# Moving a batch's normalisation, transposes and value projections between units of an attention pipeline

## The chip, the cores and the metric

One core of one Trainium2 chip runs the whole kernel. The metric is the device time of one execution in microseconds (us), the median of three runs.

## The reference

The input x has 4 batches of 512 tokens with 512 channels. A modulation vector per batch, `silu(c) @ wmod`, gives shifts, scales and gates. Then:

```
h = layernorm(x) * (1 + ca) + sa
q, k, v = h @ Wq.T + bq, h @ Wk.T + bk, h @ Wv.T + bv      # 32 heads of 16 channels
att = softmax(causal(q k^T / 4));  o = att v;  x = x + ga * (o @ Wo.T + bo)
h = layernorm(x) * (1 + cb) + sb
x = x + gb * (h @ W_base.T + b_base + LoRA mixture of the 4 active experts)
```

All of it is float32 in and out. The kernel keeps float32 accuracy by splitting each operand of a projection into a high and a low part (`HT[0]`, `HT[1]` for h; `WQ`, `WK`, `WV` likewise) and adding three products.

## The kernel before, in words

**Phase A** is attention, phase B everything after it. Phase A works in units: unit u is eight heads of one batch, so a batch has four units (`o` counts them from the loop's batch `b`, and `o % 4` is the place in the batch). There are 16 units, 0 to 15, and a start-up unit -1. The text calls units 0, 4, 8 and 12 the opening units of their batches, and 1, 5, 9 and 13 the second ones.

A unit has 12 slots (`k`). In each slot TensorE (PE) computes, for each half of the heads, a block of scores of the next unit for the row maximum (L368) and a block of scores of this unit (L384). VectorE (DVE) reduces the first kind to row maxima (L640), ScalarE (ACT) takes the exponential of the second (L590), and GpSimd (POOL) zeroes the upper triangle every third slot (L754). In slots 1, 3, 7 and 9 PE multiplies exponentials with V (`pe_pv`, L424) and transposes results (L435). At slots 1 and 7 the maxima of six slots are transposed (L407), copied by ACT (L581) and sent as extra rows of QS by a DMA of the sync queue SP (`sp_max_rows`, L823); the scores of slots 6 and 0 wait for them. L581 thus runs once at slot 1 and once at slot 7 of each unit, and marks half units in the trace. The text calls slot 1 to slot 7 the first half of a unit and slot 7 to the next slot 1 the second.

Everything else is put between these blocks by an order written out by hand:

- Projections run in pairs of 24 steps on the two 64-row halves of PE: a V pair (`("v", (vh, tt))`: head half vh, two token blocks; L449) or a Q and a K projection of one later unit (L445). `pair_groups` says in which slots of a unit the steps run. Before, every unit has one V pair in slots 4, 5 and 6: units 0 and 1 of a batch do the second heads (vh = 1) of their own batch, units 2 and 3 the first heads of the next one. The Q/K pair runs in slots 8 to 14 (slots 12 and 14 are slots 0 and 2 of the next unit); in the second unit of a batch in slots 10, 11, 12 and 14, and that pair is the first that needs the next batch's h.
- `singles_at` puts the four transposes of the next batch's normalised x (`("x", kt)`, L463) into slots 7, 8, 8 and 9 of the second unit. Each is followed, one slot later, by ACT's modulation into HF (L567), DVE's cast to the high part (L681) and POOL's subtraction for the low part (L766). HF has two buffers, so the third modulation waits for the first subtraction.
- The layer norm of the next batch runs in the second unit too: statistics (`dve_stats`, L690) in slots 0 and 1, two each, the aggregate (L695, L697) in slot 1, the inverse root on POOL (`pool_rstd`, L761), and the normalisation (`dve_xhat`, L702) in slots 3 to 6.
- SP loads that x (`sp_load_x`, L838, 1 MB into XH) in slot 8 of the opening unit. SP also copies Q and K to their head rows (`sp_heads`, L816, twelve DMAs for a pair), stores attention output (L832), and in slots 8 to 11 of unit 12 issues four gathers of LoRA weights (`sp_gather_expert`, L1305 to L1309). Its program is executed strictly in order. In slot 0 of unit 0 it copies the Q and K of unit 2, and in slot 1 it sends the maxima of unit 0's second half.

The projections of a pair share two PSUM banks, `PJ`; `s_pjf` counts how often each was emptied, `s_pj` how many projections are done, and `fill_base` numbers them.

Of the kernel before, what the change touches and what calls it, by code (L numbers as in the profile page):

```python
# [79 lines left out]
def pair_groups(o, last):  # L80


    if o < -1:
        return []
    if o < 0:
        return [((("v", (0, 0)), ("v", (0, 1))), 2, spread([(1, 0), (2, 0)])),
                ((("v", (0, 2)), ("v", (0, 3))), 4, spread([(4, 0), (5, 0)])),
                ((("q", 2), ("k", 2)), 6, spread([(8, 0), (9, 0), (10, 0), (11, 0)]))]
    u = o % FT
    if last and u > 1:  # L90
        return []
    vh, tt = ((1, 0), (1, 2), (0, 0), (0, 2))[u]
    groups = [((("v", (vh, tt)), ("v", (vh, tt + 1))), 0, spread([(k, h) for k in (4, 5, 6) for h in range(2)]))]
    if not (last and u):
        f = (u + 3) % FT
        slots = (10, 11, 12, 14) if u == 1 else (8, 10, 11, 12, 14)
        groups.append(((("q", f), ("k", f)), 6 if u == 1 else 2, spread([(k, h) for k in slots for h in range(2)])))
    return groups


def pair_number(kinds, o):

    kind, arg = kinds[0]
    if o < 0:
        return 2 if kind == "q" else arg[1] // 2
    return 3 + 2 * o + (kind == "q")


def singles_at(o, k, last):

    if o == -1 and k == 0:
        return [("q", 1, 0), ("k", 1, 1)]
    if o % FT == 1 and not last and o >= 0:
        return {7: [("x", 0, 2)], 8: [("x", 1, 3), ("x", 2, 4)], 9: [("x", 3, 5)]}.get(k, [])
    if last and o >= 2:
        return {5: [("m", 2 * o - 2, 0)], 6: [("m", 2 * o - 1, 1)]}.get(k, [])
    return []
# [60 lines left out]
def at(b, per_batch, offset):  # L178

    return b * per_batch + offset  # L180


def adaln_block_kernel(nc, x, WqT, WkT, WvT, bqkv_cols, WoT, bo, WbT, b_base, loraAT, loraBT, bias_prior, active,
# [9 lines left out]
    with ctx:  # L193
# [218 lines left out]
        def pe_pv(pe, b, g, blocks):  # L412

            f, gi = (g // 2) % 4, g % 2
            if 0 in blocks:
                bb = g // 8
                pe.wait_ge(s_mask, at(b, 16, 2 * g + 2))
                pe.wait_ge(s_oe, at(b, 8, g))
                for n in range(2):
                    pe.wait_ge(s_pjf[n], at(b, 10, 10 * bb + (FILLS_0 - 2) // 2 + (0 if f < 2 else 4)))  # L420
            for i in blocks:
                for h4 in range(4):
                    head = 8 * f + 4 * (h4 // 2) + 2 * gi + h4 % 2
                    mm = nc.tensor.matmul(PO[32 * h4:32 * h4 + VW, 128 * i:L], V[:, i, head, :],  # L424
                                          PR[:, gi, h4, BLK_OFF[i]:BLK_OFF[i] + L - 128 * i],
                                          start=(i == 0), stop=(i == PV_ORDER[-1]))
            if PV_ORDER[-1] in blocks:
                mm.then_inc(s_pv, 1)
# [276 lines left out]
        def dve_slot(dve, b, o, k, last=False):  # L705
# [30 lines left out]
                dve_gate(dve, k // 9)  # L736
            if final and k == 1:
                dve_step(dve, ("A", 0))
            if o == 1 and k < 2 and not last:
                for tt in range(2):  # L740
                    dve_stats(dve, b, 1, 2 * k + tt)
                if k == 1:
                    dve_aggregate(dve, b, 1)
            if o == 1 and 0 <= k - 3 < QB and not last:
                dve_xhat(dve, b, 1, k - 3)


        def pool_mask(pool, b, o, k):
# [21 lines left out]
        def pool_slot(pool, b, o, k, last=False):  # L770
# [13 lines left out]
                pool_residual(pool, 0, 0)  # L784
            if final and k == 10:
                pool_step(pool, ("W", 0, 0))
            if o == 1 and k == 2 and not last:
                pool_rstd(pool, b, 1)
            part = SLOTS * (o - 2) + k - 5
            if last and 0 <= part < 8:  # L790
                w, kt = part // 4, part % 4
# [48 lines left out]
        def sp_slot(sp, b, o, k, last=False):  # L840
# [3 lines left out]
                sp_max_rows(sp, b, 2 * o + 1)  # L844
            if k == 7 and not final:
                sp_max_rows(sp, b, 2 * o + 2)
            for kind, arg, fill, oo in ended(o, k, last):
                if kind in "qk":
                    sp_heads(sp, b, kind, unit_of(oo, arg), fill, "sync" if oo < 0 and arg < 2 else "all")
            if k == 11 and not first:  # L850
                sp_store_ao(sp, b, o - 1)
            if (o, k) == (0, 8) and not last:
                sp.wait_ge(s_pj, at(b, FILLS_B, FILLS_0 - 8))
                sp_load_x(sp, b, 1)
            if last and o == 0 and 0 <= k - 8 < E_ACT:
                sp_gather_expert(sp, k - 8)
            if last and o == 1 and k >= 8:
                kt = k - 8
                sp.wait_ge(s_pj, fill_base(0, True) + 2 + FILLS_B * b)
                sp.dma_start(wm_late[:, kt, :], wmod[kt * 128:(kt + 1) * 128, 2 * D:4 * D]).then_inc(s_wml[kt], 16)  # L860
            if last and o == 2 and k in (0, 1, 3, 4):
                part = (0, 1, None, 2, 3)[k]
# [663 lines left out]
        def _(sp):  # L1526
# [73 lines left out]
```

## Time and profile before

| | |
|---|---|
| median of 3 runs | 603.36 us (600.97 to 605.73) |
| the profiled execution | 599.21 us, span 597.5 us |
| mean granted clock of TensorE | 0.954 of full speed |
| PE busy | 527.2 us, 88% |
| DVE busy | 454.5 us, 76% |
| ACT busy | 304.6 us, 51% |
| POOL busy | 173.7 us, 29% |

Busy times are of one profiled execution, and the share is of the span. PE's is modelled, as matmuls are pipelined: a PE that is busy all the time need not run at its peak. All times of the trace count from the start of the span.

### The profile page before, as it was taken

To read this page: it belongs to the slowest core of one execution; us is meant where nothing else is said; L and a number is where in the kernel's file an instruction comes from. 1 tells how busy PE (TensorE), PEld (TensorE's weight loads), DVE (VectorE), ACT (ScalarE), POOL (GpSimd) and SP (SyncE) were. 2 spreads that over 40 slices of the span, in tenths; PEclk is the share of its full clock that TensorE was granted. 3 is DMA by queue.
4 is the path that set the end of the run, shared out by engine and by line. 5 is a ranking of instruction groups with operands and counts; after the bars stand their busy time and mean duration, and the time that the engine had idled before them with its cause. 6 is when DMAs were issued, how large, how long until landed. Compare 5 with 4: busy or idle time off the path is not lost. (4 is left out here: it accounts for less than half of the span.)

```text
span 597.5 us, 12682 instructions
## 1 busy us (share of the span) xinstructions
PE 527.2 (88%) x4532; PEld 370.4 (62%) x4532; DVE 454.5 (76%) x1492; ACT 304.6 (51%) x607; POOL 173.7 (29%) x342
## 2 busy tenths in 40 slices
PE   0757859889999889999988999997989989999996
PEld 0446556556766557667656666674444677787884
DVE  4536837978988888889796888886763788779764
ACT  1330326657766566676665766764667232314040
POOL 2211011352222243222225222213382643223200
PEclk9996969999999899999998999999879999899999
DMA  7686262728459472674862637639884453414011
GB/s 213 218 106 96 41 79 73 94 35 114 66 77 114 110 99 39 89 103 68 155 83 45 94 62 100 93 46 160 302 286 163 65 152 51 138 26 133 26 70 72
DMA packets 47576, 62.08 MB, mean 104 GB/s; under 512 B 8248, under 2 KB 23928, under 8 KB 47514
## 3 DMA queue, kind: packets, MB, share of 16 engines
q1 hardware_dynamic: 47130, 60.22, 51.6%
q0 software_dynamic: 384, 1.05, 1.3%
q8 instruction: 37, 0.61, 0.5%
q14 instruction: 25, 0.20, 0.2%
HBM read 26.91 MB, written 8.66 MB: 60 GB/s over the span
## 5 line engine op out<-in xcount | busy, mean ns | idle before, releaser
L640 DVE CUSTOM_DVE_ANT_0 bank<-bank,tri 128x512 f32<-128x512 f32 (+3 forms) x512 | 240.7, 512 | 57.4 <-PE bank L368 53.6
L590 ACT ACTIVATE PR<-bank 128x512 f32<-128x512 f32 (+1 forms) x384 | 194.0, 528 | 86.8 <-PE bank L384 82.0
L754 POOL TENSOR_SCALAR_AFFINE_SELECT PR<-PR 128x256 f32<-128x256 f32 x256 | 95.1, 407 | 286.7 <-ACT PR L590 286.7
L368 PE MATMUL bank<-KS,QS 48*128 48x512 f32 (+3 forms) x512 | 144.1, 340 | 20.8 <-DVE MB L640 10.3
L384 PE MATMUL bank<-QS,KS 50*128 50x512 f32 (+3 forms) x512 | 140.0, 356 | 14.2 <-ACT PR L590 7.1
L445 PE MATMUL bank<-HT,WQ 64*128 64x512 f32 (+1 forms) x360 | 108.8, 407 | 7.4 <-issue 3.6
L368 PEld LDWEIGHTS bank<-KS,QS 48*128 48x128 f32 x512 | 88.9, 192 | 41.4 <-issue 18.0
L445 PE MATMUL bank<-HT,WK 64*128 64x512 f32 (+1 forms) x360 | 107.8, 406 | 0.5 <-DVE WK L1462 0.5
L384 PEld LDWEIGHTS bank<-QS,KS 50*128 50x128 f32 x512 | 83.4, 192 | 30.7 <-ACT PR L590 17.5
L424 PE MATMUL bank<-PR,V 128*17 128x512 f32 (+3 forms) x1024 | 86.1, 457 | 0.0
L449 PE MATMUL bank<-WV,HT 64*128 64x256 f32 x768 | 69.9, 302 | 2.3 <-DVE QE L676 1.2
L445 PEld LDWEIGHTS bank<-HT,WQ 64*128 64x128 f32 (+1 forms) x360 | 60.5, 189 | 18.2 <-issue 5.9
L640 DVE DVE_READ_ACCUMULATOR2_ANT MB<- 128x1 f32 x512 | 71.4, 139 | 0.0
L449 PEld LDWEIGHTS bank<-WV,HT 64*128 64x128 f32 x768 | 60.5, 200 | 7.9 <-issue 3.2
L445 PEld LDWEIGHTS bank<-HT,WK 64*128 64x128 f32 (+1 forms) x360 | 60.8, 190 | 3.4 <-DVE WK L1462 0.9
L424 PEld LDWEIGHTS bank<-PR,V 128*17 128x17 f32 x1024 | 24.3, 99 | 51.6 <-issue 47.9
L987 PE MATMUL bank<-WB,H 128*128 128x512 f32 x192 | 48.6, 404 | 0.0
L987 PE MATMUL bank<-WO,AT 128*128 128x512 f32 x192 | 46.4, 395 | 0.0
L987 PEld LDWEIGHTS bank<-WB,H 128*128 128x128 f32 x192 | 36.2, 193 | 7.5
L987 PEld LDWEIGHTS bank<-WO,AT 128*128 128x128 f32 x192 | 35.4, 188 | 7.6 <-issue 0.4
L596 ACT ACTIVATE OE<-bank 128x512 f32<-128x512 f32 x32 | 19.1, 598 | 29.4 <-PE bank L435 20.7
L1298 POOL TENSOR_TENSOR X<-X,GBO 128x512 f32<-128x512 f32 x16 | 21.7, 1364 | 17.1 <-DMA X<-in_x 16.9
(131 smaller groups left out, 539.8 us busy)
## 6 DMA issues: line engine op xcount, KB each, us to landing
QS<-QE SPq DMA_DIRECT2D x92, 128.0 KB, 4.7
KS<-KE SPq DMA_DIRECT2D x92, 128.0 KB, 6.5
ao_dram<-AO SPq DMA_DIRECT2D x16, 256.0 KB, 3.4
wm_late<-in_wmod SPq DMA_DIRECT2D x8, 512.0 KB, 7.1
AON<-ao_dram SPq DMA_DIRECT2D x4, 1024.0 KB, 8.6
X<-in_x SPq DMA_DIRECT2D x16, 256.0 KB, 7.0
out<-T SPq DMA_DIRECT2D x16, 256.0 KB, 2.0
XH<-in_x SPq DMA_DIRECT2D x3, 1024.0 KB, 8.2
```

The costliest lines, as they stand in the source:

```text
L368: mm = nc.tensor.matmul(MX[ring_bank[entry]][:, off:off + n], QS[rows(h, 48), f, j, qb * 128:(qb + 1) * 128], KS[rows(h, 48), f, j, 0:n], ...
L384: mm = nc.tensor.matmul(ST[h][:, off:off + n], KS[rows(h, 50), f, j, i * 128:(i + 1) * 128], QS[rows(h, 50), f, j, 128 * i:L], start=True, ...
L424: mm = nc.tensor.matmul(PO[32 * h4:32 * h4 + VW, 128 * i:L], V[:, i, head, :], PR[:, gi, h4, BLK_OFF[i]:BLK_OFF[i] + L - 128 * i], start=( ...
L445: return nc.tensor.matmul(dst[:, :], W[wi][tile, kt, arg * 128:(arg + 1) * 128], HT[hi][tile, kt, :], start=start, stop=stop)
L449: return nc.tensor.matmul(dst[:, 0:256], HT[hi][tile, kt, tt * 128:(tt + 1) * 128], WV[wi][tile, kt, vh * 256:(vh + 1) * 256], start=start ...
L590: nc.scalar.activation(PR[:, gi, 2 * h + jj, FILL_OFF[s]:FILL_OFF[s] + n], ST[h][:, 0:n], ACT.Exp, scale=HD ** -0.5).then_inc(s_ex[h], 1)
L596: nc.scalar.activation(OE[:, :], PO[:, :], ACT.Copy).then_inc(s_oe, 1)
L640: last = nc.vector.tensor_tensor_reduce(out=bank_[:, off:off + n], in0=bank_[:, off:off + n], in1=tri[:, L - n:L], scale=1.0, scalar=NEG, ...
L754: last = nc.gpsimd.affine_select(out=part, in_=part, compare_op=ALU.is_ge, fill=0.0, base=0, pattern=[[0, 2], [1, 128]], channel_multiplie ...
L987: mm = nc.tensor.matmul(dst[:, :], act_parts[hi][:, kt, tt * 128:(tt + 1) * 128], w_parts[wi][:, kt, :], start=(kt == 0 and n == 0), stop= ...
L1298: nc.gpsimd.tensor_tensor(X1[:, n % 2, tt, :], X1[:, n % 2, tt, :], GBO[:, :], ALU.add).then_inc(s_xb, 1)
```

## The change

Six things are changed. (1) SP loads the x of batch 1 in the prologue and that of batches 2 and 3 in slot 8 of units 1 and 5, three units earlier than before. (2) The layer norm of batches 2 and 3 is spread: one statistics instruction in slots 2 and 8 of units 2, 3 (6, 7), one normalisation in slots 2, 5, 8, 11 of unit 4 (8). For batch 1 it is in slots 0, 2, 3, 5 (statistics) and 8, 9, 11, 0 (normalisation) of units 0 and 1. (3) The four transposes run in slots 3 and 5 of the second unit, two each. (4) Both V pairs of a batch's second heads run in its opening unit, in slots 4, 5 and 6, 8; its Q/K pair begins in slot 10; the second unit has no V pair, and its Q/K pair begins in slot 8. (5) The four gathers run in slot 8 of units 8, 9, 10, 11. (6) In unit 0 SP's copies of the Q and K of unit 2 are issued in slot 1, after the maxima instead of before. The arithmetic is the same.

```diff
+V_PAIRS = (((1, 0, (4, 5)), (1, 2, (6, 8))), (), ((0, 0, (4, 5, 6)),), ((0, 2, (4, 5, 6)),))
+X_SLOTS = {3: ((0, 0), (1, 1)), 5: ((2, 2), (3, 3))}
+NORM_FIRST = ((0, 0), (0, 2), (0, 3), (0, 5), (0, 8), (0, 9), (0, 11), (1, 0))
+NORM_LATER = ((-6, 2), (-6, 8), (-5, 2), (-5, 8), (-4, 2), (-4, 5), (-4, 8), (-4, 11))
+GATHER_UNITS = (8, 9, 10, 11)
-UNIT_FILLS = ((0, 4, 12, 16), (0, 4, 6, 8))
+UNIT_FILLS = ((0, 6, 12, 16), (0, 6, 6, 8))
...
-    if last and u > 1:
+    if last and u:
         return []
-    vh, tt = ((1, 0), (1, 2), (0, 0), (0, 2))[u]
-    groups = [((("v", (vh, tt)), ("v", (vh, tt + 1))), 0, spread([(k, h) for k in (4, 5, 6) for h in range(2)]))]
-    if not (last and u):
-        f = (u + 3) % FT
-        slots = (10, 11, 12, 14) if u == 1 else (8, 10, 11, 12, 14)
-        groups.append(((("q", f), ("k", f)), 6 if u == 1 else 2, spread([(k, h) for k in slots for h in range(2)])))
+    groups = []
+    for n, (vh, tt, slots) in enumerate(V_PAIRS[u]):
+        groups.append(((("v", (vh, tt)), ("v", (vh, tt + 1))), 2 * n, spread([(k, h) for k in slots for h in range(2)])))
+    f = (u + 3) % FT
+    slots = (8, 10, 11, 12, 14) if u else (10, 11, 12, 14)
+    groups.append(((("q", f), ("k", f)), 4 if u < 2 else 2, spread([(k, h) for k in slots for h in range(2)])))
     return groups
...
+def norm_at(b, o, k):
+    u, ops = 4 * b + o, []
+    for n in range(1, B):
+        at_ = NORM_FIRST if n == 1 else tuple((4 * n + uu, kk) for uu, kk in NORM_LATER)
+        for tt in range(QB):
+            if at_[tt] == (u, k):
+                ops.append(("stats", n, tt))
+        if at_[QB - 1] == (u, k):
+            ops.append(("aggregate", n, 0))
+        for tt in range(QB):
+            if at_[QB + tt] == (u, k):
+                ops.append(("xhat", n, tt))
+    return ops
...
     if o % FT == 1 and not last and o >= 0:
-        return {7: [("x", 0, 2)], 8: [("x", 1, 3), ("x", 2, 4)], 9: [("x", 3, 5)]}.get(k, [])
+        return [("x", kt, offset) for kt, offset in X_SLOTS.get(k, ())]
...
-            if o == 1 and k < 2 and not last:
-                for tt in range(2):
-                    dve_stats(dve, b, 1, 2 * k + tt)
-                if k == 1:
-                    dve_aggregate(dve, b, 1)
-            if o == 1 and 0 <= k - 3 < QB and not last:
-                dve_xhat(dve, b, 1, k - 3)
+            for op, n, tt in norm_at(b, o, k):
+                if op == "stats":
+                    dve_stats(dve, n, 0, tt)
...
-            for kind, arg, fill, oo in ended(o, k, last):
+            early = [] if 4 * b + o == 0 and k == 0 else ended(0, 0, last) if 4 * b + o == 0 and k == 1 else []
+            for kind, arg, fill, oo in early + (ended(o, k, last) if 4 * b + o or k else []):
...
-            if (o, k) == (0, 8) and not last:
-                sp.wait_ge(s_pj, at(b, FILLS_B, FILLS_0 - 8))
-                sp_load_x(sp, b, 1)
-            if last and o == 0 and 0 <= k - 8 < E_ACT:
-                sp_gather_expert(sp, k - 8)
+            if (o % FT, k) == (1, 8) and o > 0 and b + o // FT + 2 < B:
+                sp.wait_ge(s_pj, fill_base(o, last) + 4 + FILLS_B * b)
+                sp_load_x(sp, b + o // FT, 2)
+            if 4 * b + o in GATHER_UNITS and k == 8:
+                sp_gather_expert(sp, GATHER_UNITS.index(4 * b + o))
...
             for n in range(5):
                 sp_weights(n)
+            sp.wait_ge(s_x0, KT)
+            sp_load_x(sp, 0, 1)
             for fill, kind in enumerate("qk"):
                 sp_heads(sp, 0, kind, 0, fill, "sync")
```

## Rows read from the trace of the kernel before

**Rows 1.** Line 581, the marks: duration ns min/median/max, first and last start us.

```profile
L581 ACT ACTIVATE MT<-bank x32: 266/266/268, 61.9 to 445.5; 32x128 fp32r<-32x128 f32 x32
```

**Rows 2.** Half units: start:end, length, busy PE PEld DVE ACT POOL, clock, DMA, GB/s.

```profile
132.31:143.47 11.16, 11.10 (x129) 7.77 (x130) 9.99 (x38) 8.45 (x19) 2.97 (x8) 1.00 0.61 87
143.47:154.76 11.29, 11.29 (x111) 7.45 (x111) 9.25 (x36) 6.86 (x14) 2.96 (x8) 1.00 0.57 84
...
422.94:433.61 10.67, 10.21 (x135) 5.85 (x136) 8.69 (x36) 8.15 (x20) 5.62 (x11) 0.99 0.75 263
```

**Rows 3.** The same view, units 1, 5 and 9, the second units.

```profile
103.27:116.69 13.42, 11.19 (x127) 7.74 (x128) 13.19 (x51) 8.66 (x18) 3.98 (x9) 1.00 0.58 79
116.69:132.31 15.62, 13.49 (x125) 9.15 (x123) 11.74 (x44) 9.30 (x18) 8.14 (x12) 1.00 0.39 55
...
199.60:215.24 15.64, 12.81 (x127) 8.28 (x128) 15.08 (x55) 8.79 (x19) 3.98 (x9) 0.89 0.56 75
215.24:230.87 15.63, 13.50 (x125) 9.32 (x124) 11.74 (x44) 9.29 (x19) 8.15 (x12) 1.00 0.32 47
...
297.81:312.43 14.62, 11.49 (x127) 7.71 (x128) 14.39 (x55) 8.67 (x19) 3.98 (x9) 1.00 0.53 75
312.43:329.61 17.18, 15.05 (x125) 10.65 (x124) 11.74 (x44) 9.30 (x19) 8.14 (x12) 0.90 0.32 48
```

**Rows 4.** The same view, both halves of unit 0, then the whole of unit 4.

```profile
72.62:92.57 19.95, 13.31 (x99) 10.02 (x99) 9.62 (x42) 6.91 (x16) 2.97 (x8) 0.66 0.62 76
92.57:103.27 10.70, 10.70 (x107) 7.06 (x108) 8.99 (x33) 6.86 (x15) 2.96 (x8) 1.00 0.30 103
...
177.08:199.60 22.52, 22.46 (x236) 15.19 (x237) 18.39 (x68) 15.32 (x33) 5.93 (x16) 1.00 0.78 130
```

**Rows 5.** The same view, the second half of unit 13.

```profile
407.92:422.94 15.02, 10.94 (x71) 5.48 (x71) 8.97 (x36) 6.70 (x15) 3.56 (x12) 0.78 1.06 242
```

**Rows 6.** Timeline of PE in unit 0: start, us, instruction, [idle before <-releaser].

```profile
86.08 0.79 PE L384 MATMUL bank<-QS,KS 50*128 50x512 f32 x1 [6.17 <-DMA QS<-MT]
```

**Rows 7.** Timeline of SP's DMA issues in the prologue and in unit 0.

```profile
31.43 2.57 SPq L816 DMA_DIRECT2D QS<-QE  x4
...
70.95 3.81 SPq L816 DMA_DIRECT2D QS<-QE  x6
...
78.66 15.47 SPq L823 DMA_DIRECT2D QS<-MT  x4
```

**Rows 8.** Busy time of the engines between 25 and 30 us.

```profile
25.00:30.00 5.00, 3.85 (x10) 2.42 (x11) 3.83 (x3) 2.22 (x3) 2.55 (x2) 0.72 0.01 5
```

**Rows 9.** DMA issues on the page: KB each, median us from issue to landing.

```profile
XH<-in_x SPq DMA_DIRECT2D x3, 1024.0 KB, 8.2
```

**Rows 10.** Timeline of DVE and SP in unit 13.

```profile
398.64 0.74 DVE L676 SCALAR_TENSOR_TENSOR QE<-bank,bcol,QE 128x512 fp32r<-128x512 f32 x1
...
402.56 4.18 SPq L816 DMA_DIRECT2D QS<-QE  x6
```

**Rows 11.** Waits between 407.92 and 422.94 us: us in total, times, longest.

```profile
PE bank L368 <- DMA KS<-KE: 3.4, 1, 3.4
```

**Rows 12.** Instructions on XH, HF and HT: duration ns min/median/max, first and last start us.

```profile
L690 DVE BATCH_NORM_STATS2 lnw<-XH x16: 673/687/695, 4.7 to 300.2; 128x6 f32<-128x512 f32 x16
L702 DVE TENSOR_SCALAR XH<-XH,lnm,rstd x16: 528/537/717, 9.3 to 310.9; 128x512 f32<-128x512 f32 x16
...
L681 DVE CAST HT<-HF x12: 426/505/607, 117.9 to 320.2; 128x512 fp32r<-128x512 f32 x12
...
L567 ACT ACTIVATE HF<-bank,modT x12: 777/783/799, 117.1 to 319.4; 128x512 f32<-128x512 f32 x12
```

**Rows 13.** Timeline of PE in unit -1: half of a V pair.

```profile
58.39 1.70 PE L449 MATMUL bank<-WV,HT 64*128 64x256 f32 x24
```

**Rows 14.** PE's wait in unit 5, and the engines in the 2 us that follow.

```profile
203.95 0.50 PE L368 MATMUL bank<-KS,QS 48*128 48x512 f32 x1 [1.52 <-DVE MB L640]
...
205.00:207.00 2.00, 2.00 (x15) 0.79 (x8) 2.00 (x5) 0.12 (x1) 0.00 (x0) 0.50 0.06 24
```

More of the change, by code:

```diff
@@ L105, in pair_number @@
         return 2 if kind == "q" else arg[1] // 2
-    return 3 + 2 * o + (kind == "q")
+    before = (0, 3, 4, 6)[o % FT] + 8 * (o // FT) + 3
+    return before + (len(V_PAIRS[o % FT]) if kind == "q" else (arg[1] // 2 if o % FT == 0 else 0))
+def norm_at(b, o, k):
[11 more added lines that the diff above has]
+    return ops
 def singles_at(o, k, last):
@@ L419, in pe_pv @@
                 for n in range(2):
-                    pe.wait_ge(s_pjf[n], at(b, 10, 10 * bb + (FILLS_0 - 2) // 2 + (0 if f < 2 else 4)))
+                    pe.wait_ge(s_pjf[n], at(b, 10, 10 * bb + (FILLS_0 - 2) // 2 + (0 if f < 2 else 3)))
             for i in blocks:
@@ L738, in dve_slot @@
                 dve_step(dve, ("A", 0))
-            if o == 1 and k < 2 and not last:
-                for tt in range(2):
-                    dve_stats(dve, b, 1, 2 * k + tt)
-                if k == 1:
-                    dve_aggregate(dve, b, 1)
-            if o == 1 and 0 <= k - 3 < QB and not last:
-                dve_xhat(dve, b, 1, k - 3)
+            for op, n, tt in norm_at(b, o, k):
+                if op == "stats":
+                    dve_stats(dve, n, 0, tt)
+                elif op == "aggregate":
+                    dve_aggregate(dve, n, 0)
+                elif op == "xhat":
+                    dve_xhat(dve, n, 0, tt)
         def pool_mask(pool, b, o, k):
@@ L786, in pool_slot @@
                 pool_step(pool, ("W", 0, 0))
-            if o == 1 and k == 2 and not last:
-                pool_rstd(pool, b, 1)
+            for op, n, tt in norm_at(b, o, k - 1):
+                if op == "aggregate":
+                    pool_rstd(pool, n, 0)
             part = SLOTS * (o - 2) + k - 5
@@ L851, in sp_slot @@
                 sp_store_ao(sp, b, o - 1)
-            if (o, k) == (0, 8) and not last:
-                sp.wait_ge(s_pj, at(b, FILLS_B, FILLS_0 - 8))
-                sp_load_x(sp, b, 1)
-            if last and o == 0 and 0 <= k - 8 < E_ACT:
-                sp_gather_expert(sp, k - 8)
+            if (o % FT, k) == (1, 8) and o > 0 and b + o // FT + 2 < B:
[3 more added lines that the diff above has]
+                sp_gather_expert(sp, GATHER_UNITS.index(4 * b + o))
             if last and o == 1 and k >= 8:
                 kt = k - 8
-                sp.wait_ge(s_pj, fill_base(0, True) + 2 + FILLS_B * b)
+                sp.wait_ge(s_pj, fill_base(0, True) + 6 + FILLS_B * b)
                 sp.dma_start(wm_late[:, kt, :], wmod[kt * 128:(kt + 1) * 128, 2 * D:4 * D]).then_inc(s_wml[kt], 16)
```

## The prediction, made before the changed kernel ran

> **What bounds the kernel now.** I first cut phase A into half units at the marks of ACT's copy of the maxima [rows 1]; there are 32 of them from 61.93 to 445.51 us. Then I read the engines' busy time in each piece. Ordinary halves look alike [rows 2]: those of unit 2, the first two rows, take 11.2 and 11.3 us, PE busy practically throughout, DVE for 9.3 to 10.0 of it. A half without any projection pair, the first of unit 14, still takes 10.67 us, so the pairs mostly lie in gaps that the exchange of score blocks among PE, DVE and ACT leaves. PE, and close behind it DVE, set the pace.
>
> Four places are slower. Three are the second units of batches 0, 1 and 2 [rows 3]: 29.0, 31.3 and 31.8 us, against 22.5 for two ordinary halves, 24.6 us too much in all. In their first halves DVE is the bound: 13.19 busy of 13.42 us, 15.08 of 15.64, 14.39 of 14.62, because the layer norm lies on it. In their second halves DVE has 11.74 us of 15.6 and PE 13.5: the transposes, the chain that follows them and the whole start of the Q/K pair meet there. The fourth is the first half of unit 0, 19.95 us [rows 4]: PE stands 6.2 us, until 86.08, for the rows of maxima [rows 6], whose DMA SP issued at 78.66 us, only after the twelve copies that began at 70.95 [rows 7]. The granted clock of that half is 0.66 of 2.4 GHz, a mix of its two levels with some two thirds of the time at the lower, 1.2 GHz. A smaller stop is in unit 13 [rows 5, 11]: 3.4 us for the K rows of unit 15, then a lowered clock (0.78 over the half).
>
> **The change, part by part.** All times are of the profiled execution of 599.2 us (span 597.5); it lies 4.2 us under the median of 603.36, and I carry the difference over unchanged.
>
> *Unit 0, first half.* The mark at 72.62 is the copy of the maxima; their DMA is now issued right behind it, about 73 us, instead of at 78.66. PE needs them 6.17 us before 86.08, at 79.9: the 6.2 us go. At a clock of 0.66, 0.68 of the half's 19.95 us, 13.6, passed at the lower level; less the stop, 7.4 us of work ran at half rate and would take half of that at full rate, 3.7 less if all of it streamed; I take 3. Against that come three statistics, 3 x 0.687 = 2.1 us [rows 12], which lift DVE from 9.6 to 11.7, and part of the second V pair, some 1.7 us of PE. 19.95 - 6.2 - 3 + 2.1 = 12.85, taken as 13.0 because PE's 1.7 overlaps only in part: **-7.0**. Ends: -5 (the clock stays low for other reasons) and -8.5. The twelve copies now follow the maxima: issued from 74.3 to 82.0 (7.7 us as before), landed at most 7.4 later, as the maxima behind them did. Unit 1 asks for them in its slot 0, about 95; that cover is 6 us.
>
> *Load of x in the prologue.* SP now waits for the first four transposes before it copies the first Q. These transposes are of the x from which that Q is computed, so the wait is over long before. The first copies go out at 31.43 [rows 7], and from 25 to 30 us the DMA engines are idle (share 0.01, [rows 8]). 1 MB lands in 8.2 us in midst of other work [rows 9] and has this idle time ahead of the copies: 0. Without that cover the price would be those 8.2 us. The later loads (units 1 and 5, slot 8) find SP with only the maxima of slot 7 before them and have more than two units to land: 0.
>
> *Unit 0, second half.* Three normalisations and one in the next slot 0, 4 x 0.537 = 2.1 us on DVE, 8.99 busy of 10.70 [rows 4]: 11.1 of DVE, so I expect 11.5: **+0.8** (0 to +2).
>
> *Opening units 4, 8, 12.* Each gains a V pair. Half of a pair occupies PE for 1.70 us, of which 0.28 is the last matmul's own length [rows 13], so a pair costs 2.9 of PE. Unit 4 is PE-busy for 22.46 of 22.52 us [rows 4]; were PE truly full, all 2.9 would show. But the second half of an ordinary unit carries less fill at the same length [rows 2], and 1.1 us of the pair and the later start of the Q/K pair fall there. The normalisations, 2 x 0.537 per half in units 4 and 8, keep DVE at or under 11.1. I take +1.8 for each of three: **+5.4** (0 to +3.5 each; the value lies at the PE side as PE's row is the nearer).
>
> *Second units 1, 5, 9.* First half: out go the V pair, the statistics, the aggregate and the normalisations (at least 2 x 0.687 + 4 x 0.537 = 3.5 us of DVE behind the mark); in come 16 transposes and four casts, 4 x 0.5 = 2.0 of DVE, and 4 x 0.78 = 3.1 of ACT [rows 12]. DVE: 9.99 [rows 2] + 2.0 = 12.0; ACT: at most 8.45 + 3.1 = 11.6. DVE must wait for ACT before the casts of slots 4 and 6, so I add 0.9: 12.9 us. Ends: 11.2 (all hidden) and 15.6 (the chain costs what it costs now). Second half: transposes and chain are gone, the Q/K pair begins two slots sooner as in any other unit; 11.4. Together 24.3 against 29.04, 31.27 and 31.80: -4.7, -7.0, -7.5, **-19.2**.
>
> *Units 2, 3, 6, 7.* One statistics instruction of 0.69 in each of eight halves, DVE at 9.3 to 10.0 before: mostly in its slack. **+1.0** (0 to 5.5).
>
> *Unit 13.* Q of unit 15 was ready at 399.4, but SP had the gathers and the maxima to send first, so its copies went out at 402.56, 3.2 us late [rows 10]; the K copies behind them are what PE waits for [rows 11]. The gathers now lie in units 8 to 11, where SP has nothing between slots 8 and 11: 0 there. The V pair leaves slots 4 to 6, behind that Q/K pair, so PE arrives earlier at the same wait and gains nothing by it beyond the 3.2 that the copies gain, plus some low clock: **-3.5** (0 to -5).
>
> Sum: -7.0 + 0.8 + 5.4 - 19.2 + 1.0 - 3.5 = **-22.5**; the profiled execution would take 576.7, the median 580.9: **581 us**. Phase B is untouched.
>
> **The rivals.** (a) *The hand-over stays as long.* The chain of transpose, ACT, DVE, POOL is moved, not shortened; in slots 4 and 6 the exponentials queue behind two modulations (1.6 us) on ACT, and PE's next scores behind them, with no fill to cover it. For: in the half that holds the chain now, PE, DVE and POOL are all short of full (13.5, 11.7 and 8.1 of 15.6 us, [rows 3]), so it is the hand-over that costs. Against: only two transposes now follow each other in a slot pair, and a Q/K pair no longer waits behind them. First halves at 15.6: gain 2.0 + 4.3 + 4.8 = 11.1 in place of 19.2, sum -14.4, **589 us**.
> (b) *The opening units become the bound.* V pair and normalisations show in full, 2.9 + 2.1 = 5.0 in each of three, and all 5.5 of statistics: -7.0 + 0.8 + 15 - 19.2 + 5.5 - 3.5 = -8.4, **595 us**. Against: ordinary second halves have slack.
> (c) *The reordering of unit 0 doesn't do what it says*, as the rows of maxima still land late: about -16, **587 us**.
> (d) *All goes better* (first halves of 11.5, opening units +0.5): -31, **572 us**.
> (e) *The clock, the one that ends slower.* In unit 5 PE waited 1.52 us and was then granted 0.50 for at least 2 us, at 1.2 of 2.4 GHz [rows 14]. The emptied slots 4 to 7 of units 1, 5 and 9 could lower it each time, and if it stayed low to the unit's end, about 5 us of PE work in the first half and 11 in the second would take twice as long: +16 in each, 48 in all, **629 us**. It decides the sign when each of the three units does more than 7.5 us of PE work at 1.2 GHz. Against: unit 9's first half, with PE busy for 11.5 of 14.6 us, kept 1.00, and the half with no pairs at all 0.99 [rows 2, 3].
> The Trainium skill ("TensorE: Matmul & The Clock Gate", The HAM clock gate) makes this the rule that speaks against the change: throttled is the default state and only activity releases it. By that rule alone a unit relieved of PE work is the one at risk; the half of unit 14 at 0.99 does not bear it out at this density.
>
> **How the numbers follow.** Forecast 0.62, (a) 0.14, (b) 0.07, (c) 0.05, (d) 0.06, (e) 0.06. The forecast's own range is 574 to 590, from the ends of its terms, which won't all fall on one side. The range 571 to 592 takes in (a), (c), (d), and leaves out (b), (e) and tails. What a measurement here can tell from no change is about 1%, 6 us; so faster by over 1%, under 597.3, is 0.90 (all but (e) and what of (b) falls above that), within 1% 0.05, slower 0.05.
>
> **What would show it.** The marks of L581: unit 0's first half near 13 us without a DMA wait before L384; unit 1, 5, 9 first halves near 13 with ACT's HF and DVE's casts in them, second halves near 11.4; opening units near 24.3; PE's wait for KS<-KE in unit 13 gone or under 1.5 us; ordinary halves at most 0.3 longer; granted clock in units 1, 5, 9 at 1.00. It would be wrong if the first halves of the second units stayed over 15 us (a), if opening units came near 27 (b), or if clocks near 0.5 stood in emptied slots (e).

## The result, and the profile after

The changed kernel takes 586.8 us (584.7 to 591.3, 4 runs) against 603.9 (601.0 to 605.7, 4 runs): a ratio of 0.975, 95% interval 0.970 to 0.980. Beside other kernels it was run again: 589.6 us against 602.5, ratio 0.980 (0.975 to 0.985). Medians are of all executions, while ratios and intervals leave out those in a slower state (two of the seven behind 603.1, one of the seven behind 600.9, one of the four behind 577.3 below), so a ratio need not be the quotient of the medians. The forecast was 581 in a range of 571 to 592, so direction and range held; the gain is 17 us where 22.5 were forecast. The profiled execution took 585.9 us, span 584.2, that is 13.3 under the profiled one of before.

Cut at the marks of ACT's copy of the maxima (now line 604), the second units look like this. The view is the busy time of the engines in stretches, of the changed kernel: start:end, length, busy time of PE, PEld, DVE, ACT and POOL, granted clock, DMA share, GB/s. Units 1 and 9, first and second halves:

```profile
96.06:109.77 13.71, 11.61 (x97) 7.17 (x97) 12.49 (x43) 10.55 (x20) 7.51 (x12) 1.00 0.70 93
109.77:121.08 11.31, 11.31 (x111) 7.46 (x112) 9.88 (x42) 6.86 (x15) 3.63 (x9) 1.00 0.64 149
...
286.84:300.56 13.72, 11.59 (x97) 7.17 (x99) 12.20 (x41) 10.55 (x21) 7.53 (x12) 1.00 0.70 93
300.56:311.86 11.30, 11.30 (x111) 7.47 (x112) 9.85 (x42) 6.86 (x15) 3.62 (x9) 1.00 0.42 59
```

Against [rows 3] the second halves have become ordinary ones, 11.3 us in place of 15.6 to 17.2. The first halves stand at 13.7, whatever they took before (13.4, 15.6, 14.6), and DVE no longer fills them: 12.2 to 12.5.

The same view of the changed kernel for unit 0 (first half), unit 4, and units 12 to 14 half by half:

```profile
69.94:84.54 14.60, 13.08 (x123) 10.59 (x123) 12.16 (x51) 6.91 (x16) 4.01 (x9) 0.77 0.85 108
...
166.07:179.16 13.09, 12.31 (x151) 8.88 (x151) 11.45 (x40) 8.56 (x18) 3.35 (x8) 1.00 0.69 92
179.16:191.27 12.11, 12.11 (x133) 8.55 (x134) 10.12 (x38) 7.41 (x17) 3.35 (x8) 1.00 0.39 58
...
356.28:369.26 12.98, 12.32 (x151) 8.89 (x152) 10.54 (x38) 8.55 (x19) 2.96 (x8) 1.00 0.70 96
369.26:381.36 12.10, 12.10 (x133) 8.54 (x133) 9.43 (x36) 7.41 (x16) 2.96 (x8) 1.00 0.36 55
381.36:393.49 12.13, 11.14 (x81) 5.78 (x81) 9.81 (x38) 7.88 (x17) 2.96 (x8) 0.83 0.66 89
393.49:407.38 13.89, 13.09 (x71) 6.34 (x71) 8.71 (x36) 6.76 (x14) 3.56 (x12) 0.62 0.96 248
407.38:420.26 12.88, 12.52 (x135) 6.63 (x135) 8.69 (x36) 8.20 (x19) 5.61 (x11) 0.77 0.77 271
420.26:431.99 11.73, 10.35 (x64) 4.71 (x64) 9.70 (x35) 8.76 (x20) 10.45 (x14) 0.79 0.87 269
```

Three things are to be seen. The opening units take 25.1 to 25.2 us, 2.7 to 3.0 more than before, and unit 12, which has no normalisation in it, takes as long as unit 4 to 0.1 us. Unit 0's first half is 5.4 us shorter than in [rows 4], still at a clock of 0.77. And units 13 and 14 have a low clock with no stop for a DMA: the wait of [rows 11] is gone, yet unit 13 takes 26.0 us (26.5 before) and unit 14 takes 24.6, where it took 22.6 before (10.67 and 11.90 us) with its first half at 0.99 [rows 2].

All stretches together, changed minus before, from one profiled execution of each:

| stretch | forecast | measured |
|---|---|---|
| unit 0, first half | -7.0 | -5.35 |
| unit 0, second half | +0.8 | +0.82 |
| opening units 4, 8, 12 | +5.4 | +8.55 |
| second units 1, 5, 9 | -19.2 | -17.1 |
| units 2, 3, 6, 7 | +1.0 | +0.9 |
| unit 13 | -3.5 | -0.5 |
| unit 14 | 0 | +2.0 |
| units 10, 11 | 0 | -0.2 |
| ahead of unit 0's first mark | 0 | -2.7 |
| unit 15 from its slot 1, and phase B | 0 | +0.2 |
| sum | -22.5 | -13.3 |

Of the -2.7 ahead of the first mark, 1.0 is not the change's. In both kernels PE there waits for the first modulation weights, until 13.96 us before and 12.96 after; in the second profile of the changed kernel it waited until 14.23, and its first mark stood at 71.33 in place of 69.94:

```profile
14.23 1.03 PE L1410 MATMUL bank<-PR,silu_c 128*4 128x256 f32 x8 [14.23 <-DMA PR<-in_wmod]
```

From the end of that wait to the mark it is 58.7 us before, 57.0 and 57.1 in the two profiles of the changed kernel, and 57.1 to 58.8 in the nine profiles of the experiments below, so whether the other 1.7 is the change's stays open.

The sum between unit 0's first mark and the last one, -10.8, is less than the 17 us between the medians. The one profile of before is of an execution that took 599.2 us, 4.7 under its median, and that of after lies 0.9 under its own. Where the slower executions of before lose their time no profile shows.

### The profile page after: what moved, and what is told of

It is laid out like the page before. It is cut to its first block and busy times, and to the rows that moved or that the text cites. A ratio compares the mean times of both kernels' runs of the same rounds, so it can differ in the third digit from the quotient of the medians.

```text
span 584.2 us, 12682 instructions
## 1 busy us (share of the span) xinstructions
PE 527.2 (90%) x4532; PEld 367.5 (63%) x4532; DVE 456.5 (78%) x1492; ACT 304.8 (52%) x607; POOL 175.8 (30%) x342
## 3 DMA queue, kind: packets, MB, share of 16 engines
q0 software_dynamic: 384, 1.05, 1.3%
## 5 line engine op out<-in xcount | busy, mean ns | idle before, releaser
L663 DVE CUSTOM_DVE_ANT_0 bank<-bank,tri 128x512 f32<-128x512 f32 (+3 forms) x512 | 241.0, 512 | 47.7 <-PE bank L391 43.7
L777 POOL TENSOR_SCALAR_AFFINE_SELECT PR<-PR 128x256 f32<-128x256 f32 x256 | 97.6, 417 | 262.9 <-ACT PR L613 262.9
L391 PE MATMUL bank<-KS,QS 48*128 48x512 f32 (+3 forms) x512 | 143.8, 342 | 11.9 <-DMA KS<-KE 7.3
L407 PE MATMUL bank<-QS,KS 50*128 50x512 f32 (+3 forms) x512 | 139.6, 359 | 10.9 <-ACT PR L613 10.4
L468 PE MATMUL bank<-HT,WQ 64*128 64x512 f32 (+1 forms) x360 | 106.1, 400 | 4.0 <-POOL HT L1540 2.4
L468 PE MATMUL bank<-HT,WK 64*128 64x512 f32 (+1 forms) x360 | 105.4, 400 | 0.5 <-DVE WK L1487 0.5
L447 PE MATMUL bank<-PR,V 128*17 128x512 f32 (+3 forms) x1024 | 87.6, 463 | 0.0
L472 PE MATMUL bank<-WV,HT 64*128 64x256 f32 x768 | 65.0, 299 | 5.3 <-ACT V L582 2.4
L472 PEld LDWEIGHTS bank<-WV,HT 64*128 64x128 f32 x768 | 57.0, 199 | 10.6 <-ACT V L582 3.6
L468 PEld LDWEIGHTS bank<-HT,WK 64*128 64x128 f32 (+1 forms) x360 | 59.6, 186 | 3.3 <-DVE WK L1487 0.9
L619 ACT ACTIVATE OE<-bank 128x512 f32<-128x512 f32 x32 | 19.1, 597 | 31.3 <-PE bank L458 22.8
```

The costliest lines, as they stand in the source:

```text
L391: mm = nc.tensor.matmul(MX[ring_bank[entry]][:, off:off + n], QS[rows(h, 48), f, j, qb * 128:(qb + 1) * 128], KS[rows(h, 48), f, j, 0:n], ...
L407: mm = nc.tensor.matmul(ST[h][:, off:off + n], KS[rows(h, 50), f, j, i * 128:(i + 1) * 128], QS[rows(h, 50), f, j, 128 * i:L], start=True, ...
L468: return nc.tensor.matmul(dst[:, :], W[wi][tile, kt, arg * 128:(arg + 1) * 128], HT[hi][tile, kt, :], start=start, stop=stop)
L472: return nc.tensor.matmul(dst[:, 0:256], HT[hi][tile, kt, tt * 128:(tt + 1) * 128], WV[wi][tile, kt, vh * 256:(vh + 1) * 256], start=start ...
L619: nc.scalar.activation(OE[:, :], PO[:, :], ACT.Copy).then_inc(s_oe, 1)
L663: last = nc.vector.tensor_tensor_reduce(out=bank_[:, off:off + n], in0=bank_[:, off:off + n], in1=tri[:, L - n:L], scale=1.0, scalar=NEG, ...
```

## The experiments

**The layer norm alone.** The kernel before, with x loaded early (for batches 2 and 3 in slot 10 of units 1 and 5) and normalised as in the change:

```diff
-            if o == 1 and k < 2 and not last:  ...  (statistics, aggregate, normalisation in unit 1)
+            for op, n, tt in norm_at(b, o, k):  ...
-            if (o, k) == (0, 8) and not last:
+            if (o % FT, k) == (1, 10) and o > 0 and b + o // FT + 2 < B:
```

> The kernel before with the layer norm alone moved: x loaded early (batch 1 in the prologue, the others in slot 10 of units 1 and 5), normalised over the earlier units as in the change; transposes, V pairs, gathers and the order of copies as before. Theory (DVE bound the first halves of the second units, hand-over and Q/K pair the second halves): first halves fall from 13.4, 15.6 and 14.6 to about 11.3 us, second halves stay at 15.6 to 17.2, opening units gain under 0.5; about 9 us less, 594. Rival (the norm only takes the place of an idle PE): first halves stay above 13, 2 us less or so.

Measured 593.5 us against 603.1, ratio 0.989 (0.981 to 0.997): a gain, near the 594 expected. The same view of this kernel, units 1 and 5:

```profile
101.60:112.52 10.92, 10.87 (x127) 7.71 (x128) 10.38 (x42) 8.46 (x18) 2.96 (x8) 1.00 0.63 87
112.52:130.91 18.39, 16.26 (x125) 11.44 (x124) 11.16 (x40) 9.30 (x19) 8.13 (x12) 0.81 0.55 109
198.70:209.61 10.91, 10.86 (x127) 7.71 (x128) 10.14 (x40) 8.45 (x19) 2.96 (x8) 1.00 0.64 90
209.61:226.80 17.19, 15.06 (x125) 10.78 (x123) 11.16 (x40) 9.30 (x18) 8.15 (x12) 0.90 0.58 115
```

The norm was the bound of the first halves: without it they are ordinary ones, 10.9 us. But unit 1 gives it all back in its second half, 18.4 in place of 15.6, unit 5 gives back 1.6 of 4.7, unit 9 nothing of 3.7. The clock there is 0.81 and 0.90, where the kernel before had 1.00 and 1.00, and the hand-over itself is untouched by the norm. These are waits of this kernel in unit 1's second half (who for whom, total us, times, longest):

```profile
ACT HF L586 <- POOL HT L785: 2.4, 1, 2.4
...
DVE HT L700 <- ACT HF L586: 1.4, 1, 1.4
```

The third modulation waits for POOL's first subtraction, DVE for the modulation, and the Q/K pair behind them.

**The V pairs alone.** The kernel before, with the second heads' V pairs both in the opening units; the transposes stay in slots 7, 8, 8 and 9, and the Q/K pair begins in slot 10 in opening and second units:

```diff
+V_PAIRS = (((1, 0, (4, 5)), (1, 2, (6, 8))), (), ((0, 0, (4, 5, 6)),), ((0, 2, (4, 5, 6)),))
+X_SLOTS = {7: ((0, 0),), 8: ((1, 1), (2, 2)), 9: ((3, 3),)}
-    slots = (10, 11, 12, 14) if u == 1 else (8, 10, 11, 12, 14)
+    slots = (8, 10, 11, 12, 14) if u > 1 else (10, 11, 12, 14)
```

> The kernel before with the V pairs alone moved: both second-head pairs in the opening units (slots 4, 5 and 6, 8), Q/K pair there in slots 10 to 14; the second units have no V pair, everything else (x load, norm, transposes in 7, 8, 8, 9, gathers, order of copies) as before. Theory (the opening units are PE-full and pay the pair whole, the second units' first halves are bound by DVE and their second halves by the hand-over, so they gain nothing from it): opening units about 25, second units as before, unit 13 and 14 with a low clock; 6 to 10 us more than before, about 611. Rival (PE relief shortens the second units by as much): within 3 us of before.

Measured 614.1 us against 602.5, ratio 1.018 (1.013 to 1.023): slower, by more than the 611 expected. Units 4 and 8 take 25.1 us. The second units do not pay it back; unit 9 of this kernel, with the same transposes, norm and Q/K pair as before and no V pair:

```profile
307.07:322.21 15.14, 11.34 (x81) 6.07 (x82) 14.03 (x54) 8.05 (x17) 4.03 (x9) 0.80 0.62 82
322.21:341.07 18.86, 16.71 (x125) 11.75 (x124) 11.15 (x40) 9.31 (x19) 8.14 (x12) 0.80 0.23 36
```

That is 34.0 us against 31.8 in [rows 3], with less work in it, at a clock of 0.80; units 1 and 5 take 31.2 and 32.5 against 29.0 and 31.3, also at clocks of 0.76 to 0.90. So the norm alone is worth 1.1% and the V pairs alone cost 1.8%, while the whole change gains 2.0 to 2.5%. By the program's order, what the V pairs buy is that HT is free by slot 3, so that the transposes can precede the Q/K pair by three slots and more. That the moved transposes bring the rest is inferred from what the two parts leave over: no run moves them alone.

**The order of SP's copies in unit 0 undone.** The changed kernel, with

```diff
-            early = [] if 4 * b + o == 0 and k == 0 else ended(0, 0, last) if 4 * b + o == 0 and k == 1 else []
-            for kind, arg, fill, oo in early + (ended(o, k, last) if 4 * b + o or k else []):
+            for kind, arg, fill, oo in ended(o, k, last):
```

> The changed kernel with one part undone: in unit 0 the twelve copies of the Q and K of unit 2 are again issued before the rows of maxima. Theory (order of SP's queue cost the stop): the first half of unit 0 goes from 14.6 back to about 20 us with a wait of some 6 us for the maxima, the rest is unchanged; 5 to 6 us more, about 592. Rival (the stop was cured by the other parts, the earlier x load above all): under 1 us more.

Measured 591.8 us against 603.1, ratio 0.986 (0.978 to 0.995). Unit 0's first half, and PE's wait in it:

```profile
70.44:90.65 20.21, 15.92 (x123) 12.90 (x123) 12.39 (x51) 7.10 (x16) 4.01 (x9) 0.66 0.62 75
```

```profile
PE bank L407 <- DMA QS<-MT: 3.4, 1, 3.4
```

The half is 5.6 us longer, the forecast of the theory. The stop itself is 3.4 us, no longer 6.2, presumably as PE has the second V pair ahead of it; the other 2 us lie in PE's busy time, 15.9 us against 13.1, at a clock of 0.66 against 0.77. In this kernel SP issues the copies at 68.80 and 72.66 and the maxima at 76.52; in the changed one the copies follow at 71.54. Here are the latter, SP's timeline in the changed kernel (the first row merges four issues; the last two of them end at 71.49):

```profile
59.52 11.97 SPq L847 DMA_DIRECT2D QS<-MT  x4
71.54 3.80 SPq L840 DMA_DIRECT2D QS<-QE  x6
75.39 3.81 SPq L840 DMA_DIRECT2D KS<-KE  x6
```

Twelve copies of 128 KB occupy SP for 7.7 us, and what stands behind them in SP's program, 8 KB of maxima, is late by that. The Trainium skill ("DMA: Bandwidth & Descriptors", Issuing engines are not separate DMA queues) says of the time to issue a DMA that it "is usually small relative to the DMA itself". For one copy the trace agrees, 0.6 us of SP against a median of 4.7 to 6.9 us to landing; twelve in a row are what add up.

**The gathers back in unit 12.** The changed kernel, with

```diff
-            if 4 * b + o in GATHER_UNITS and k == 8:
-                sp_gather_expert(sp, GATHER_UNITS.index(4 * b + o))
+            if last and o == 0 and 0 <= k - 8 < E_ACT:
+                sp_gather_expert(sp, k - 8)
```

> The changed kernel with one part undone: the four gathers are again in slots 8 to 11 of unit 12. Theory (they held up the copies for unit 15 by 3.2 us): PE's wait for those K rows at the end of unit 13 comes back, longer than before (4 to 6 us, as the V pair is no longer ahead of it), and the time rises by 3 to 6 us, to about 591. Rival (low clock in unit 13 already hides the copies): the wait is 0 to 2 us and the time rises by under 2.

Measured 591.3 us against 603.1, ratio 0.985 (0.976 to 0.993): above the two results of the changed kernel, but the intervals overlap, and its profile does not put the difference where the theory has it. A wait for the K rows of unit 15 is back (2.7 us, where 4 to 6 were expected), the halves of unit 13 take 12.7 and 14.3 us, and those of unit 14 take 10.7 and 10.6: together 48.3, where the changed kernel has 50.6 in both its profiles, and where the kernel with the copies first, whose units 13 and 14 are those of the changed one, has 47.0:

```profile
388.76:400.74 11.98, 10.99 (x81) 5.71 (x81) 9.80 (x38) 7.88 (x17) 2.97 (x8) 0.86 0.60 90
400.74:412.54 11.80, 10.93 (x71) 5.50 (x71) 8.67 (x36) 6.69 (x15) 3.56 (x12) 0.77 1.05 271
412.54:424.96 12.42, 12.06 (x135) 6.33 (x136) 8.68 (x36) 8.20 (x20) 5.61 (x11) 0.81 0.77 267
424.96:435.79 10.83, 8.93 (x64) 4.18 (x64) 8.86 (x31) 8.76 (x19) 10.43 (x14) 0.94 1.02 327
```

So the same program takes 47.0 or 50.6 us there, as the clock falls. What makes the execution with the late gathers longer is its first mark at 73.78 and unit 9 at a clock of 0.75 and 0.89 (27.4 us in place of 25.0); unit 9 has the same clocks in two kernels below that keep the gathers early. With the V pair gone from unit 13, what the early gathers gain is smaller than what the clock varies by, and this run does not tell it.

**The last batch's V pairs left in place.** The changed kernel, but units 12 and 13 with one V pair each in slots 4, 5, 6, and unit 12's Q/K pair from slot 8:

```diff
-    if last and u:
+    late = 4 * BATCH[0] + o >= 12
+    if late and u > 1:
         return []
-    for n, (vh, tt, slots) in enumerate(V_PAIRS[u]):
+    for n, (vh, tt, slots) in enumerate((((1, 2 * u, (4, 5, 6)),)) if late else V_PAIRS[u]):
...
-    slots = (8, 10, 11, 12, 14) if u else (10, 11, 12, 14)
+    slots = (8, 10, 11, 12, 14) if u or late else (10, 11, 12, 14)
```

> The changed kernel, but in the last batch the second heads' V pairs stay where they were before: one in unit 12, one in unit 13 (slots 4, 5, 6), and unit 12's Q/K pair begins in slot 8. Theory (the emptied unit 13 loses the clock): unit 12 goes from 25.1 to about 22.2 us, unit 13 from 26.0 to 22.5-23 and unit 14 from 24.6 to about 22.5, with granted clocks over 0.9 where they were 0.83, 0.62 and 0.77; in all 7 to 8 us less, about 579. Rival (the late weight loads, a DMA share near 1.0, slow units 13 and 14): their clocks and lengths stay, the V pair only moves from unit 12 to 13; 0 to 3 us less, 584 to 587.

Measured 582.9 us against 603.1, ratio 0.971 (0.963 to 0.980), where about 579 was expected; the interval overlaps those of the changed kernel, 0.970 to 0.980 and 0.975 to 0.985. The same view, this kernel's unit 9, then units 12 to 14:

```profile
287.70:302.92 15.22, 14.22 (x97) 8.44 (x97) 13.03 (x44) 10.63 (x20) 8.16 (x12) 0.75 0.74 96
302.92:315.13 12.21, 12.21 (x111) 8.39 (x111) 9.24 (x36) 6.86 (x14) 2.96 (x8) 0.89 0.25 40
359.53:370.44 10.91, 10.86 (x127) 7.61 (x127) 9.99 (x38) 8.46 (x18) 2.97 (x8) 1.00 0.63 90
370.44:381.72 11.28, 11.28 (x111) 7.44 (x112) 9.23 (x36) 6.86 (x15) 2.96 (x8) 1.00 0.59 82
381.72:392.62 10.90, 10.85 (x127) 7.59 (x127) 9.97 (x38) 8.45 (x18) 2.97 (x8) 1.00 0.63 90
392.62:404.78 12.16, 10.23 (x71) 5.12 (x71) 8.86 (x36) 6.71 (x14) 3.56 (x12) 0.86 1.05 266
404.78:415.45 10.67, 10.19 (x135) 5.71 (x135) 8.68 (x36) 8.20 (x19) 5.62 (x11) 1.00 0.81 265
415.45:426.74 11.29, 9.09 (x64) 4.15 (x64) 9.29 (x34) 8.76 (x19) 10.45 (x14) 0.92 1.06 341
```

Unit 12 falls from 25.1 to 22.2 us, the whole price of a pair, 2.9. Unit 13 does not rise by it: it falls too, from 26.0 to 23.1, and unit 14 from 24.6 to 22.0. Between these two profiles that is 8.5 us from one pair that stays where it was. Not all of it is sure to be the pair's. Five profiles of kernels without a V pair in unit 13 give 12.0 to 12.7 us at clocks of 0.82 to 0.88 for its first half, and five with it or with work in its place, and with the early gathers, 10.7 to 10.9 at 1.00 (11.5 at 1.00 in the two with the pair and the late gathers): there the outcome is the same each time. The three halves that follow vary from execution to execution. Units 13 and 14 together take 45.0 us here, 47.8 in both profiles of the kernel with the same pair and single transposes below, and without the pair 47.0 to 50.7. The DMA share is as high as before (1.05 in unit 13's second half), so the loads are not what slowed these units. Here the early gathers show their gain: unit 13 is 3.4 us shorter than in the kernel before, close to the 3.5 of the forecast, and of PE's 3.4 us for the K rows 1.1 are left:

```profile
PE bank L397 <- DMA KS<-KE: 1.1, 1, 1.1
```

**More work in unit 13.** The changed kernel, with 48 products like those of the V pair in its emptied slots, whose result is not read:

```diff
+            if last and o == 1 and k in (4, 5, 6):
+                for par in range(2):
+                    pe.wait_ge(s_pjf[par], at(b, 10, (fill_base(0, True) + 6) // 2))
+                for n in range(8):
+                    for which in range(2):
+                        pe_product("v", (1, 2 + which), n, PJ[which], slice(64 * which, 64 * which + 64), True, True)
```

> The changed kernel with work added whose result is never read: 48 products like those of one V pair in slots 4, 5 and 6 of unit 13, into the two free PSUM banks. Theory (what unit 13 lost is the clock): with more work it gets shorter, unit 13 from 26.0 to 23-24 us and unit 14 from 24.6 to about 22, granted clocks over 0.9; about 582. Rival (units 13 and 14 are slowed by the DMAs or by their own chain): the 2.9 us of added work come on top or vanish in the waits, 586 to 589.

Measured 588.8 us against 602.5, ratio 0.976 (0.971 to 0.980), beside 589.6 for the changed kernel on the same chip. The theory had 582, and the median lies in the rival's 586 to 589; the profile says which of the two holds where. The same view, units 13 and 14 of this kernel:

```profile
387.36:398.08 10.72, 10.72 (x129) 7.61 (x129) 9.70 (x38) 7.76 (x16) 2.96 (x8) 1.00 0.61 85
398.08:411.07 12.99, 10.36 (x71) 5.16 (x71) 8.98 (x38) 6.70 (x15) 3.56 (x12) 0.87 1.05 244
411.07:421.73 10.66, 10.20 (x135) 5.71 (x135) 8.68 (x36) 8.20 (x20) 5.61 (x11) 1.00 0.82 272
421.73:435.05 13.32, 9.87 (x64) 4.50 (x64) 9.98 (x35) 8.87 (x19) 10.41 (x14) 0.85 0.98 314
```

The half that received the work is 1.4 us *shorter* (10.7 for 12.1), unit 13 is 2.3 shorter, and unit 14's first half 2.2: more work, less time, at a granted clock of 1.00 in place of 0.83 and 0.77. The second half of unit 14 is 1.6 longer, with a wait of PE for the rows of maxima in it (2.2 us), so that 2.9 of 50.6 us are gained in this execution, no more than the kernel with the copies first gained without any added work; the median gains 0.8, within its uncertainty. With the run before this shows the cause for unit 13's first half: emptied of its pair it is granted a lower clock, and it loses more by that than the pair had cost. For the halves behind it, and for the median, it is not shown. The Trainium skill ("TensorE: Matmul & The Clock Gate", The HAM clock gate) has the throttled state as the default that activity lifts; this run agrees with it.

**The changed kernel once more**, with no edit, beside the last run and the next one on the same chip:

> The changed kernel itself, beside the others on this chip. Theory (its executions differ where the clock falls or not, and in when the first weights land): median 585 to 588, the halves of units 2 to 8 as in its first profile to 0.1 us, the first mark and the clock in units 9 and 13 not. Rival: the spread has other places.

The median, 589.6 us, is above the expected 585 to 588. Its halves of units 2 to 8 are those of the first profile to 0.1 us, unit 9 again has 1.00 and 13.7 us, and units 13 and 14 have the same granted clocks, 0.83, 0.62 and 0.77. Clocks in units 9 and 13 that differ between the two profiles were expected and did not come: in both the low level stands in the same place.

**One transpose per slot.** The kernel with the last batch's pairs in place, and

```diff
-X_SLOTS = {3: ((0, 0), (1, 1)), 5: ((2, 2), (3, 3))}
+X_SLOTS = {3: ((0, 0),), 4: ((1, 1),), 5: ((2, 2),), 6: ((3, 3),)}
```

> The changed kernel with the last batch's V pairs left as before (one each in units 12 and 13), and the four transposes of the second units one by one in slots 3, 4, 5 and 6 instead of two in 3 and two in 5. Theory (in the first halves of the second units PE waits for exponentials that queue behind two modulations on ACT, 2.0 us in unit 1): with one modulation per slot these halves go from 13.7 to about 12.5 us, three times, and the kernel to about 579. Rival (the hand-over ACT, DVE, POOL costs per transpose, not per bunch): 13.7 or more stays, 582 to 584.

This is the fastest kernel of the study. Measured 577.5 us against 602.5, ratio 0.958 (0.954 to 0.962), and once more 579.5 against 600.9, ratio 0.966 (0.960 to 0.972). Unit 1 of this kernel in the same view:

```profile
98.05:110.32 12.27, 11.46 (x96) 7.07 (x96) 11.68 (x42) 10.15 (x20) 6.75 (x11) 1.00 0.67 90
110.32:121.80 11.48, 11.48 (x111) 7.63 (x111) 9.99 (x41) 6.86 (x15) 4.26 (x9) 1.00 0.76 160
```

The median is under the expected 579. The first halves of units 1, 5 and 9 all stand at 12.3 us in place of 13.7, at clock 1.00, and the second ones lose 0.2. The wait that went is PE's for the exponentials. First the changed kernel, then this one, both in unit 1's first half:

```profile
PEld bank L407 <- ACT PR L613: 2.9, 4, 1.7
PE bank L407 <- ACT PR L613: 2.0, 2, 1.5
```

```profile
PEld bank L413 <- ACT PR L619: 0.4, 2, 0.2
PE bank L436 <- ACT PR L619: 0.6, 1, 0.6
```

**Work to keep the clock up, once more.** The same kernel with eight transposes of the identity at the end of each of slots 8 to 11 of unit 13 and 0 to 4 of unit 14:

```diff
+            if last and (o == 1 and k > 7 or o == 2 and k < 5):
+                ...
+                for n in range(8):
+                    nc.tensor.transpose(PJ[n % 2][:, 0:128], ident[:, :], ident[:, :])
```

> The kernel with the last batch's V pairs split and single transposes, and work added whose result is never read: eight 128x128 transposes of the identity at the end of each of the slots 8 to 11 of unit 13 and 0 to 4 of unit 14, into the two free PSUM banks. Theory (the rest of what units 13 and 14 lose is the clock, 0.80, 0.79 and 0.77 in their last three halves): unit 13's second half from 12.3 to about 11, unit 14 from 12.7 and 11.9 to about 10.7 and 10.7, clocks over 0.9; 3 us less than without, about 574. Rival (there the DMAs and the chain of exponentials bound it, or the added work stands in PE's way): no gain, or up to 4 us more.

> The same kernel without the added work, for comparison: 577 to 578; the halves of unit 13 and 14 about 10.9, 12.2, and then either 10.7 and 11.3 or 12.7 and 11.9, as the clock falls.

Measured 577.3 us with the work and 579.5 without, ratios 0.959 (0.952 to 0.966) and 0.966 (0.960 to 0.972). The intervals overlap, so these runs do not settle whether the 3 us of the theory are gained. The profiles show that where the work was added the clock came and the time did not. Unit 13's second half and unit 14's first, with the work, then without it:

```profile
387.28:400.62 13.34, 13.32 (x119) 8.92 (x119) 8.78 (x36) 6.53 (x14) 3.58 (x12) 1.00 1.02 265
400.62:412.87 12.25, 12.24 (x159) 7.87 (x159) 8.75 (x36) 8.28 (x20) 5.64 (x11) 1.00 0.74 262
```

```profile
388.04:400.28 12.24, 10.57 (x71) 5.15 (x71) 8.82 (x36) 6.69 (x14) 3.58 (x12) 0.81 1.05 268
400.28:413.04 12.76, 12.40 (x135) 6.63 (x135) 8.68 (x36) 8.21 (x19) 5.62 (x11) 0.78 0.82 289
```

At 1.00 the first is 1.1 us longer than at 0.81, the second 0.5 shorter than at 0.78, and the next half another 1.0 shorter (10.9 for 11.9). The three halves together gain 0.4 us, where the theory had 3. PE is busy for all of the 13.3 us: there the added work stands in its way, as the rival said, and costs about what its clock returns.

## Why the prediction was right, and where it was wrong

The main term, the second units, was right in its mechanism and near in its size: 25.0 us each, forecast 24.3. The second halves came at 11.3 for 11.4, and the first at 13.7 for 12.9. The step mis-sized there is the 0.9 us for the hand-over: it was set down as a wait of DVE for ACT, but the wait that counts is PE's for exponentials behind two modulations, rival (a)'s mechanism at part of its price. One transpose per slot took 1.4 us of it away per unit, and gave 0.2 back in the second half. That the second halves shrink because the transposes moved is inferred from the norm alone and the V pairs alone, neither of which did it.

The opening units were put at +1.8 and measured +2.7 to +3.0. The step that failed is the discount on the pair. The row of unit 4 showed PE busy 22.46 of 22.52 us, and the argument that ordinary second halves have slack was set against it. The run that leaves one pair out of unit 12 gives the price: 2.9, all of it. That is rival (b)'s half on PE; its other half, the normalisations in full, is refuted by unit 12, where there are none and the length is the same.

Unit 0 gave 5.35 for 7.0. The stop went as forecast and comes back when the order is undone. The term mis-sized is the clock: 3 us were credited for work at the full level, as if all of the half's low level would go with the stop, and the half still has 0.77. Part of the low level had stood ahead of the stop already, at 76 to 78 us, and it is there in the changed kernel too, from 72 to 78 us, after a stretch from 69.94 in which PE was busy for 1.22 of 2.06 us. Here the kernel before, then the changed one:

```profile
76.00:78.00 2.00, 2.00 (x21) 2.00 (x21) 1.17 (x5) 0.96 (x2) 0.00 (x0) 0.50 1.06 119
```

```profile
74.00:76.00 2.00, 2.00 (x22) 2.00 (x21) 1.68 (x8) 0.65 (x2) 0.00 (x0) 0.50 1.11 132
```

Units 13 and 14 are where the prediction was wrong. -3.5 was forecast for unit 13 and nothing for unit 14; they measured -0.5 and +2.0. The step reads "so PE arrives earlier at the same wait and gains nothing by it beyond the 3.2 that the copies gain, plus some low clock". The gathers' 3.4 are real while PE keeps its V pair there. The term put at nothing is the clock: taking 2.9 us of work out of a unit with no other projections put its first half at 0.83, and the next two halves stood at 0.62 and 0.77. Against the kernels with the pair in place (45.0 and twice 47.8) that cost units 13 and 14 2.8 to 5.6 us of 50.6, besides the 2.9 in unit 12; the one profile without the pair that took 47.0 shows how much of this the execution decides. That is rival (e)'s mechanism, but mostly not in its place: it was looked for in units 1, 5 and 9, where it came only in some executions (unit 9 at 0.75), and the row of unit 14 at 0.99 was taken as a defence. That half has 2.1 us of modulation products in slots 5 and 6, which unit 13 after the change has not; yet the same half, without any change to it, was granted 0.77 to 0.81 in six of the twelve profiles, so the row was no safe defence.

The rest held to 0.2 us: unit 0's second half, the statistics, the x loads, the phases untouched. Rival (c) is refuted by the order undone.

## What to carry to other kernels

When work is moved off a unit that shall become shorter, ask what TensorE does there afterwards: a stretch without fill can lose more by its clock than the moved work cost, as unit 13's first half did. Price a piece moved into a place where the busy view shows an engine at 99% in full. And spread the links of a chain over slots, one each, when the same engine also feeds the critical product: two modulations in a row cost 1.4 us that one at a time did not.

And compare more than one profile before putting a number on what the clock costs: the halves in question differed by 3.6 us between two kernels that have the same program there.

## What the runs showed of the hardware

The same instructions can be granted either clock. Unit 9's first half takes 13.7 us at 1.00 in three profiles (the changed kernel's two, and that with the copies first), and 15.2 at 0.75 in the three with the gathers back, with the pair left in place and with the added work, none of which alters anything in that unit's products; in those three its second half follows with 12.2 to 12.3 for 11.3. One execution loses 2.4 us there and another none. No stop of PE that only the three at 0.75 have came before it. The halves of units 7 and 8 agree to 0.1 us in all six; the one thing that goes with the outcome is unit 6's second half, whose end lies 47.7 us ahead. Its row of the changed kernel, then of the kernel with the pair left in place:

```profile
227.39:239.15 11.76, 11.76 (x111) 7.69 (x112) 9.78 (x37) 6.86 (x15) 2.96 (x8) 1.00 0.62 81
```

```profile
228.69:239.99 11.30, 11.30 (x111) 7.54 (x111) 9.70 (x37) 6.85 (x14) 2.96 (x8) 1.00 0.61 83
```

It takes 11.65 to 11.76 us where unit 9 keeps 1.00 and 11.30 to 11.33 where it does not. How the one would bring the other no run shows; the cause stays open. The kernel with single transposes, whose first halves take 12.3 us, had 1.00 in unit 9 in all three profiles (one of them with the added transposes in units 13 and 14).
